# Attention stage of a transformer block on one core: paired PSUM banks for the row maxima, dense splits read from PSUM, one dense bank, one low part moved to GpSimd

**Trace summary.** One profiled execution on the slowest core, in us unless ns is written; L12 is line 12 of the kernel. 1 busy time (PEld: TensorE's weight loads), 2 busy tenths in 40 slices (PEclk: granted clock), 3 DMA queues, 4 the chain that ended last, 5 costly groups with the idle time before them and its releaser, 6 DMA issues. The chain is left out here.

```text
span 3009.1 us, 53747 instructions
## 1 busy us (share of the span) xinstructions
PE 2700.5 (90%) x19682; PEld 1429.5 (48%) x19896; DVE 2071.3 (69%) x3366; ACT 1142.4 (38%) x2047; POOL 1071.1 (36%) x600
## 2 busy tenths in 40 slices
PE   8678889779988889887776999999999999999997
PEld 5344555445554455544443444444444444444443
DVE  2459999899989999999976746533655445534554
ACT  1344756556655666645543312111122112111211
POOL 0126566556656566666651012100310012100310
PEclk7789999889999899998778999999999999999999
DMA  6022000210012000120005310010001000110001
GB/s 254 2 70 72 18 22 22 83 50 18 22 49 79 28 23 19 49 80 22 23 12 180 113 47 1 36 36 1 8 8 64 1 1 8 36 36 1 8 8 63
DMA packets 48838, 125.56 MB, mean 42 GB/s; under 512 B 9224, under 2 KB 9352, under 8 KB 43164
## 3 DMA queue, kind: packets, MB, share of 16 engines
q1 hardware_dynamic: 48576, 122.02, 12.5%
HBM read 75.70 MB, written 21.05 MB: 32 GB/s over the span
## 5 line engine op out<-in xcount | busy, mean ns | idle before, releaser
L815 POOL TENSOR_TENSOR p_lo<-p 128x1024 f16<-128x1024 f32 x384 | 781.9, 2045 | 603.0 <-ACT p L741 600.8
L741 ACT ACTIVATE p<-s_exp 128x512 f32<-128x512 f32 x1024 | 559.7, 604 | 398.7 <-PE s_exp L585 396.4
L891 DVE TENSOR_REDUCE half_max<-s_max 128x1 f32<-128x512 f32 x1024 | 655.4, 682 | 79.6 <-PE s_max L565 71.2
L1223 ACT ACTIVATE fr<-hid,cols 128x512 f32<-128x512 f32 x256 | 175.9, 687 | 967.2 <-PE hid L1173 965.3
L565 PE MATMUL s_max<-k_st,q_st 96*128 96x512 f16 x1024 | 421.0, 415 | 117.2 <-DVE half_max L891 96.6
L1306 DVE CAST a_hi<-fr 128x512 f16<-128x512 f32 x256 | 123.7, 483 | 565.3 <-ACT fr L1223 560.2
L1274 POOL TENSOR_TENSOR frstd<-fvar_eps,minus_half 128x4 f32<-128x4 f32 x25 | 25.5, 1022 | 1080.3 <-DVE fvar_eps L1336 1080.3
L1173 PE MATMUL hid<-fh_hi,wf_hi 128*128 128x512 f16 x1024 | 388.8, 380 | 6.7 <-DVE fh_lo L1308 6.7
L1173 PE MATMUL hid<-fh_hi,wf_lo 128*128 128x512 f16 x1024 | 388.6, 379 | 4.0 <-issue 0.2
L1188 PE MATMUL acc<-wf_hi,a_lo 128*128 128x512 f16 x1024 | 388.1, 379 | 3.0
L1188 PE MATMUL acc<-wf_hi,a_hi 128*128 128x512 f16 x1024 | 388.1, 379 | 0.0
(11 more groups left out here) (156 smaller groups left out, 3569.1 us busy)
## 6 DMA issues: line engine op xcount, KB each, us to landing
stage<-in_ada SPq DMA_DIRECT2D x12, 1024.0 KB, 8.5
xr<-in_x SPq DMA_DIRECT2D x40, 256.0 KB, 3.6
x_dram<-xr SPq DMA_DIRECT2D x40, 256.0 KB, 2.4
fx<-x_dram SPq DMA_DIRECT2D x10, 1024.0 KB, 4.8
fgates<-in_w SPq DMA_DIRECT2D x10, 1024.0 KB, 4.8
xt<-in_x SPq DMA_DIRECT2D x8, 1024.0 KB, 10.4
q_st<-qk_hi SPq DMA_DIRECT2D x128, 64.0 KB, 2.0
k_st<-qk_hi SPq DMA_DIRECT2D x128, 64.0 KB, 2.0
```

The lines of the kernel that those rows point to most:

```text
L741: nc.scalar.activation(p32[r % RING][:, i % 2, :], s_exp[i % 2][:], ACT.Exp, scale=SCALE).then_inc(exp_done, 1)
L815: nc.gpsimd.tensor_tensor(p_lo[r % RING][:].rearrange("p c n -> p (c n)"), flat, flat.bitcast(BF16)[:, 1::2], ALU.subtract).then_inc(lo_po ...
L891: nc.vector.reduce_max(half_max[:, e, s // 2, s % 2:s % 2 + 1], s_max[s % 3][:], AX_X).then_inc(sm_free, 1)
L1223: nc.scalar.activation(r32[n % 4][:], src, func, bias=bias, scale=scale).then_inc(r32_full, 1)
```

**Timings so far.**

- median of 3 runs: 3011.01 us (3006.61, 3014.48, 3011.01)
- span of the profiled execution: 3009.1 us (no time of its own is listed for it beyond the three above)
- PE busy: 2700.5 us, 90%
- VectorE (DVE) busy: 2071.3 us, 69%
- ScalarE (ACT) busy: 1142.4 us, 38%
- GpSimd (POOL) busy: 1071.1 us, 36%

**Task.**

```python
def attention(h, Wqkv, bqkv, Wproj, bproj):
    qkv = (h @ Wqkv + bqkv).reshape(B, L, 3, H, HD)
    q, k, v = jnp.moveaxis(qkv, 2, 0)
    attn = jnp.einsum('blhd,bmhd->bhlm', q, k) * HD ** (-0.5)
    attn = _softmax(attn, axis=-1)
    out = jnp.einsum('bhlm,bmhd->blhd', attn, v).reshape(B, L, D)
    return out @ Wproj + bproj
h = layernorm(x, g1, be1) * (1.0 + scale_msa) + shift_msa
x = x + gate_msa * attention(h, Wqkv, bqkv, Wproj, bproj)
...
x = x + gate_mlp * (gelu(layernorm(x, g2, be2)... @ W1 + b1) @ W2 + b2)
```

**Patch.** Wider maxima, one pass of ScalarE per dense result, one dense bank.

The three half-banks of `s_max` and one of the two `bg` banks become two buffers of two banks each. One reduction takes all 1024 scores of 128 rows, so that `half_max` and its combination go. The row of maxima is two banks long and is copied by one instruction. ScalarE writes only the high part of `qk`, `v` and `o` results; VectorE reads the fp32 value from PSUM (with the bias added, for `qk`). Only `x` results keep `r32`. With one `bg` bank a new dense result waits for VectorE's low part of the one before it; ScalarE and VectorE take a dense result at the start of a slot. VectorE keeps the low part of pair 7 and GpSimd makes the other seven. `normalise` of a head moves into slots 1 and 4 of the next.

```diff
-DVE_PAIRS = (3, 7)
-SM_AT = ((0, 1, 2), (3, 4, 5), (6, 7), (8, 9), (10, 11), (12, 13), (14, 15), ())
+DVE_PAIRS = (7,)
+SM_AT = ((0, 1), (2,), (3,), (4,), (5,), (6,), (7,), ())
...
-    s_max = [ctx.enter_context(nc.psum_tensor(f"s_max{i}", [P, TILE], F32)) for i in range(3)]
+    s_max = [ctx.enter_context(nc.psum_tensor(f"s_max{i}", [P, 2, TILE], F32)) for i in range(2)]
-    bg = [ctx.enter_context(nc.psum_tensor(f"bg{i}", [P, TILE], F32)) for i in range(2)]
+    bg = ctx.enter_context(nc.psum_tensor("bg", [P, TILE], F32))
...
             def dense_piece(b, h, r):
-                out = bg[n % 2]
+                out = bg
                 if part == 0:
-                    before = order[n - 2] if n >= 2 else None
+                    before = order[n - 1] if n else None
                     if before and before[0] == "p":
                         pe.wait_ge(gated_done, b * 8 + before[1] + 1)
                     elif before:
-                        pe.wait_ge(bg_hi, b * NSP + sp_at[before] + 3)
+                        pe.wait_ge(bg_lo, b * NSP + sp_at[before] + 1 + R32)
...
+                for j in range(2):
+                    mm = nc.tensor.matmul(s_max[(SM_USES * h + i) % 2][:, j, :], q[0:STACK, i * P:(i + 1) * P],
+                                          k[0:STACK, j * TILE:(j + 1) * TILE], start=True, stop=True)
+                mm.then_inc(sm_full, 1)
...
-            def for_split(n, done, src, places, **func):
-                nc.scalar.activation(r32[n % R32][:], src, ACT.Identity, **func)
+            def high(done, places, **func):
                 for piece, place in places:
                     ins = nc.scalar.activation(place, piece, ACT.Identity, **func)
                 ins.then_inc(done, 1)
...
             def take_row(b, h):
-                for u in range(NT):
-                    act.wait_ge(mrow_full, b * (2 * H) + 2 * h + u + 1)
-                    nc.scalar.copy(q_st[h % NST][STACK:STACK + 1, u * TILE:(u + 1) * TILE],
-                                   s_max[(SM_HALVES + u) % 3][STACK:STACK + 1, :]).then_inc(mrow_done, 1)
+                act.wait_ge(mrow_full, b * H + h + 1)
+                nc.scalar.copy(q_st[h % NST][STACK:STACK + 1, :].rearrange("p (u n) -> p u n", u=NT),
+                               s_max[(SM_USES * h + GPB) % 2][STACK:STACK + 1, :, :]).then_inc(mrow_done, 1)
...
+            def qk_low(x, done, c, u):
+                tok = slice(u * TILE, (u + 1) * TILE)
+                nc.vector.scalar_tensor_tensor(out=qk_lo[:, c, tok], in0=x, scalar=t["cols"][:, C_QK + c:C_QK + c + 1],
+                                               in1=qk_hi[:, c, tok], op0=ALU.add, op1=ALU.subtract).then_inc(done, 1)
...
             def take_max(b, h, i):
-                nc.vector.reduce_max(half_max[:, e, s // 2, s % 2:s % 2 + 1], s_max[s % 3][:], AX_X).then_inc(sm_free, 1)
-                if s == SM_HALVES - 1:
-                    nc.vector.tensor_tensor(row_max[:, e, :], half_max[:, e, :, 0], half_max[:, e, :, 1],
-                                            ALU.max).then_inc(both_done, 1)
+                nc.vector.tensor_reduce(row_max[:, e, i:i + 1], s_max[(SM_USES * h + i) % 2][:], mybir.AxisListType.XY,
+                                        ALU.max).then_inc(sm_free, 1)
+                if i == GPB - 1:
                     nc.vector.tensor_scalar(neg_max[:, e, :], row_max[:, e, :], -1.0 / M_UNIT, None,
                                             ALU.mult).then_inc(max_done, 1)
...
-                        if r == 4:
-                            low_part(b, h, 3)
```

More of the change, by code:

```diff
@@ L30 @@
 ACT = mybir.ActivationFunctionType
-AX_X = mybir.AxisListType.X
 P = 128
@@ L74 @@
 LAG = 3
-DVE_PAIRS = (3, 7)
-SM_HALVES = 2 * GPB
-SM_AT = ((0, 1, 2), (3, 4, 5), (6, 7), (8, 9), (10, 11), (12, 13), (14, 15), ())
+DVE_PAIRS = (7,)
+SM_USES = GPB + 1
+SM_AT = ((0, 1), (2,), (3,), (4,), (5,), (6,), (7,), ())
 ROW_AT = 7
@@ L274, in attention @@
     p_lo = [sb(f"p_lo{i}", [P, 2, TILE], F16) for i in range(RING)]
-    half_max = sb("half_max", [P, 2, GPB, 2], F32)
     row_max = sb("row_max", [P, 2, GPB], F32)
@@ L285, in attention @@
     ln_ab = sb("ln_ab_att", [P, 2, KC], F32)
-    s_max = [ctx.enter_context(nc.psum_tensor(f"s_max{i}", [P, TILE], F32)) for i in range(3)]
+    s_max = [ctx.enter_context(nc.psum_tensor(f"s_max{i}", [P, 2, TILE], F32)) for i in range(2)]
     s_exp = [ctx.enter_context(nc.psum_tensor(f"s_exp{i}", [P, TILE], F32)) for i in range(2)]
     pv = ctx.enter_context(nc.psum_tensor("pv", [P, TG, P], F32))
-    bg = [ctx.enter_context(nc.psum_tensor(f"bg{i}", [P, TILE], F32)) for i in range(2)]
+    bg = ctx.enter_context(nc.psum_tensor("bg", [P, TILE], F32))
     def work(i):
-        return (*s_max, bg[1])[i][:]
+        return s_max[i // 2][:, i % 2, :]
     places = {1: [("p", 0), ("p", 1), ("p", 2)], 2: [("p", 3), ("p", 4), ("p", 5)], 3: [("p", 6), ("p", 7)],
@@ L341, in attention @@
     sm_free = sem("sm_free")
-    both_done = sem("both_done")
     max_done = sem("max_done")
@@ L375, in attention, with filled @@
     R_END = NT * R_TILE
-    def filled(h, r, slots):
-        h, r = divmod(8 * h + r - slots, 8)
+    def filled(h, r):
+        h, r = divmod(8 * h + r - 1, 8)
         task, part, parts = dense.get((h, r), (None, 0, 0))
@@ L527, in dense_piece @@
                     elif before:
-                        pe.wait_ge(bg_hi, b * NSP + sp_at[before] + 3)
+                        pe.wait_ge(bg_lo, b * NSP + sp_at[before] + 1 + R32)
                     else:
-                        pe.wait_ge(bg_hi, b * NSP + n + 1)
+                        pe.wait_ge(bg_lo, b * NSP + R32)
                 if kind == "o":
@@ L552, in dense_piece, with scores_for_max @@
                     mm.then_inc(bg_full, 1)
-            def scores_for_max(b, h, s):
+            def scores_for_max(b, h, i):
                 q, k = q_st[h % NST], k_st[h % NST]
-                i, j = divmod(s, 2)
-                if s == 0:
+                if i == 0:
                     pe.wait_ge(stack_in[h % NST], b * (16 * HEAD_DMAS * HEADS_OF_SLOT) + 16 * HEAD_DMAS * (h // NST + 1))
-                if s in (1, 2):
-                    pe.wait_ge(mrow_done, b * (2 * H) + 2 * h + s)
-                else:
-                    pe.wait_ge(sm_free, b * (SM_HALVES * H) + SM_HALVES * h + max(s - 2, 0) + 1)
-                nc.tensor.matmul(s_max[s % 3][:], q[0:STACK, i * P:(i + 1) * P], k[0:STACK, j * TILE:(j + 1) * TILE],
-                                 start=True, stop=True).then_inc(sm_full, 1)
+                if i == 1:
+                    pe.wait_ge(mrow_done, b * H + h + 1)
+                else:
+                    pe.wait_ge(sm_free, b * (GPB * H) + GPB * h + max(i - 1, 0) + 1)
+                for j in range(2):
+                    mm = nc.tensor.matmul(s_max[(SM_USES * h + i) % 2][:, j, :], q[0:STACK, i * P:(i + 1) * P],
+                                          k[0:STACK, j * TILE:(j + 1) * TILE], start=True, stop=True)
+                mm.then_inc(sm_full, 1)
             def row_of_maxima(b, h):
@@ L573, in row_of_maxima @@
                         i = TG * u + g
-                        mm = nc.tensor.matmul(s_max[(SM_HALVES + u) % 3][STACK:STACK + 1, g * P:(g + 1) * P],
+                        mm = nc.tensor.matmul(s_max[(SM_USES * h + GPB) % 2][STACK:STACK + 1, u, g * P:(g + 1) * P],
                                               neg_max[:, e, i:i + 1], t["ident16"][:], start=True, stop=True)
-                    mm.then_inc(mrow_full, 1)
+                mm.then_inc(mrow_full, 1)
             def scores_for_exp(b, h, i):
                 half, kc = i // 8, i % 8
-                if kc == 0:
-                    pe.wait_ge(mrow_done, b * (2 * H) + 2 * h + half + 3)
+                if i == 0:
+                    pe.wait_ge(mrow_done, b * H + h + 2)
                 pe.wait_ge(exp_done, b * (16 * H) + 16 * h + i + 1)
@@ L616, in window @@
                         sm = SM_AT[r] if h + 1 < H or not last else ()
-                        for s in sm[0:1]:
-                            scores_for_max(b, h + 1, s)
+                        for i in sm[0:1]:
+                            scores_for_max(b, h + 1, i)
                         scores_for_exp(b, h, 2 * r)
                         scores_for_exp(b, h, 2 * r + 1)
-                        for s in sm[1:2]:
-                            scores_for_max(b, h + 1, s)
+                        for i in sm[1:]:
+                            scores_for_max(b, h + 1, i)
                         if r >= LAG:
@@ L626, in window @@
                             use_pair(b, h - 1, r - LAG + 8)
-                        for s in sm[2:]:
-                            scores_for_max(b, h + 1, s)
                         if r == ROW_AT and (h + 1 < H or not last):
@@ L641, in _ @@
                     if fc >= 2:
-                        pe.wait_ge(r_hi, R_TILE * u + fc - 1)
+                        pe.wait_ge(r_lo, R_TILE * u + fc - 1)
```

(123 more changed lines are left out.)

**Predicted.** VectorE was taken to bound the attention, and TensorE after the change; 135 us saved over 52 heads plus 36 us over the last twelve, less 15 us for the single bank, gave about 155 us: 2855 us, range 2805 to 2930 us.

**Outcome.** The kernel now needs 1.3% more time.

The changed kernel takes 3050.4 us (median of 4 runs, 3047.99 to 3050.98) against 3011.36 us before: a ratio of 1.0132, 95% interval 1.0117 to 1.0146. It is slower by 39 us, where 155 us of gain were forecast. The whole loss lies in the attention: the last normalisation starts at 1601 us where it started at 1560 us. About 25 of these 41 us lie in the last heads, which have no dense work: from the 53rd to the 64th `neg_max` (the scaled maxima of a head, one instruction each) 224.3 us pass where 199.6 us passed. The 52 heads before them took 15 us more together, so they came out about even, where 135 us were to be saved.

What follows compares the result with a forecast made beforehand.

Steps and rivals of the forecast that it cites:

- 135 us were to be saved: Attention heads with dense work: each falls to about 19.6 us, 2.6 us saved, over 52 heads 135 us.
- The bound: Attention: VectorE binds before, at 20.4 us a head; after, it needs 16.4 us and TensorE binds at 19.1 us busy.
- The savings: VectorE per head: combination 0.84 us, one low part 1.78, cheaper qk low part 0.7, eight reductions 0.7; together 4.0 us.
- 3 us each were to be saved: Twelve last heads, short of VectorE alone: about 3 us saved each, 36 us.
- GpSimd grows by about 2 us, which does not bind: GpSimd gets a seventh low part: its 13.4 us a head grow by about 2 us without becoming the limit.
- The strongest way to be slower: Single dense bank stalls TensorE about 1 us at each of 48 dense results in four batches: 190 us, time about 3045 us.
- 15 us stood in the sum: One dense bank puts transposes, ScalarE and VectorE in series in two heads of a batch: 15 us taken back.

**Why the prediction was wrong.**

The main cause of the loss: the change moves the two normalisations that VectorE makes per head (`o_sum`, an addition, and `o_rows`, a product) out of slot 7, the end of a head, where GpSimd has nothing to do, into slots 1 and 4, where GpSimd subtracts low parts. There these operations of two SBUF operands wait for GpSimd's running instruction of 1.9 us; `o_rows` went from 292 to 1168 ns and `o_sum` from 262 to 707 ns. With the normalisations alone put back into slot 7, the changed kernel takes 2947.7 us in place of 3050.4, which is faster than before the change (3010.6 us). Moved alone in the kernel before, they make it 3211.3 us. With GpSimd's operations cut to 32 of 1024 columns, the two places differ by 2.7 us.

Forecast and measurement lie about 195 us apart (2855 and 3050.4 us). The place of the normalisations accounts for about 103 us of that; about 93 us are left when it is put right (2947.7 against 2855 us).

- **The bound**, VectorE now and TensorE at 19.6 us a head after the change, was half right. VectorE did lose work, but from 560 to 915 us it is still busy for 300 us, 18.8 us a head where 16.4 were forecast. TensorE is busy for 301 of the same 355 us, so it never became the limit, and neither engine is full: they wait for each other. From 200 to 1300 us TensorE's wait for VectorE to free the buffers of scores fell from 62.6 to 16.4 us, as the change meant it to, but its wait for `neg_max`, the scaled maxima, grew from 46.9 to 79.4 us (with the normalisations put back it is 44.6 us). Two lines from before the change, then two of the changed kernel (total us, times, longest):

```profile
PE s_max L565 <- DVE half_max L891: 62.6, 41, 4.4
PE s_max L574 <- DVE neg_max L897: 46.9, 29, 3.6
...
PE s_max L572 <- DVE neg_max L893: 79.4, 49, 3.9
...
PE s_max L562 <- DVE row_max L889: 16.4, 21, 1.4
```

- **The savings** by row were right or off by little. Eight reductions of 1213 ns replace sixteen of 683 ns, 1.2 us a head where 0.7 us was estimated; a qk low part fell from 1371 to 743 ns where 680 ns was forecast; the combination of maxima, 0.84 us, went.
- **The failed step: the sum has no term for the moved normalisations.** The prediction treated the same instructions in another slot as the same cost. They cost 2.6 us more a head, and `neg_max`, next to GpSimd's last low parts, 0.57 us more (467 to 1034 ns): 3.2 us against forecast savings of 4.0 us. They had also cost little before, since at a head's end VectorE waits for scores anyway; in the middle they delay the maxima that TensorE waits for. In heads without dense work, where 3 us each were to be saved, a head went from 18.1 to 20.4 us on average (eleven heads).
- **"GpSimd grows by about 2 us, which does not bind"** was the second half of the same error. GpSimd's busy share says nothing about what it blocks. With the normalisations back in slot 7, `o_rows`, `o_sum` and `neg_max` still took 644, 521 and 1192 ns, 1.9 us a head more than before the change: GpSimd, with a seventh low part, is often still at work there, and with its operations cut short the three take 292, 264 and 172 ns in the same slot. The rows gave the hint: the low part on VectorE was read as 1.78 us of work, and takes 1.22 us when GpSimd's operations are short; the rest was waiting. Giving the low part to GpSimd still gained with the moved normalisations: with it back on VectorE, the changed kernel takes 3209.6 us, 159 us more.
- **The strongest way to be slower, a stall of about 1 us at the single dense bank for each dense result,** gave a time of 3045 us. That the chip came so near to it is chance. From 200 to 1300 us TensorE's operations wait about 41 us in all for that bank to be emptied (1 us before, with two banks), where 190 us were named for this case and 15 us stood in the sum. That is no trifle, but by itself it did not turn the gain into a loss: with the normalisations alone put back, TensorE still waits 34 us for the bank, and the kernel is 63 us faster than before the change.

```profile
PE bg L495 <- DVE h_lo L854: 23.6, 27, 1.8
PE bg L512 <- DVE gated L881: 15.1, 10, 2.2
PE bg L502 <- DVE h_lo L854: 2.0, 3, 0.7
```

- **What stays open:** what the 93 us are made of. The 1.9 us a head that are left on VectorE and the 41 us at the bank are candidates; the single bank by itself was not tried. With GpSimd's operations cut short and the normalisations in slot 7 the kernel takes 2794.9 us, 153 us less than with full operations and below the forecast, but how much of that is blocking of VectorE, and how much is GpSimd's own latency to TensorE, no run tells apart.

The Trainium skill, "SBUF — State Buffer", section "Who interferes with whom", would have named the mechanism ahead of the run: two SBUF inputs on VectorE contend with GpSimd's reads. The runs agree, with `o_sum` at 707 ns as an addition of two inputs and 395 ns as a reduction of one.

**What to carry to other kernels.**

Before an operation of VectorE is moved, look at what GpSimd does at its new place: an operation with two SBUF inputs beside a long GpSimd operation cost up to the rest of that operation (0.29 us became 1.80 us), while a reduction of SBUF (389 to 403 ns) and the qk low part, which reads one operand from PSUM (736 to 752 ns), kept their time. Blocking shows as a longer duration of the blocked instruction and as "busy", not as a wait, so compare min, median and max of one shape instead of busy shares. Work placed where an engine idles anyway costs little; whether moving it out has a price at equal durations is not shown here (2.7 us, within the spread, when GpSimd's operations were short).

**What the runs showed of the hardware that was not expected.**

- `neg_max`, 128x8 with one SBUF tensor as input, waits for GpSimd too: 172 ns with short GpSimd operations, 1034 ns on average in the changed kernel. The Trainium skill, "SBUF — State Buffer", section "Who interferes with whom", lists `tensor_scalar`, the operation of `neg_max`, among those that can, under conditions, use both ports and then contend; this trace shows it for a tiny one.
- A single VectorE reduction over two PSUM banks took 1213 ns against 2 x 683 ns for two, and did not lengthen beside GpSimd (1199 to 1226 ns over 402 of them).
- A 128x1024 subtraction of two SBUF operands on VectorE took 1216 ns when GpSimd's operations were short and 1776 ns on average in the kernel before the change.
